# Adaptive layer norm, chunked retention and a two-expert mixture on one core: twelve full blocks between the last batches' steps, deeper output rings and another order inside a slot

## The chip, the cores and the metric

The kernel runs on one core of a Trainium2 chip. The metric is device time in microseconds of one execution, on the same inputs; lower is better. All data are float32.

## The reference

`x` is 16 batches of 512 tokens with 128 features. Six modulation rows per batch come from `silu(c) @ wmod`. Then:

```python
h = layernorm(x) * (1 + ca) + sa
x = x + ga * (h + (alpha * reads(h, W_write, decay)) @ W_read.T)      # retention, 2 heads of 64, causal, decaying
h = layernorm(x) * (1 + cb) + sb
x = x + gb * moe(h)
# moe, per token: the two best of 8 experts by h @ router_w.T, softmax of the two logits as weights,
# out = sum over the two of weight_e * (gelu(h @ w1[e].T + b1[e]) @ w2[e].T + b2[e])
```

The kernel computes the retention in chunks of 128 tokens with a state carried from chunk to chunk. The experts have 256 hidden features.

## The kernel before

**Batches in slots.** The first part goes over the 16 batches in slots `s`. In slot `s` the engines work on up to four batches at once: `a = s` (normalize, transpose, values, keys, scores, state updates), `b = s - 1` (reads, mix, residual, second statistics), `c = s - 2` (second normalization turned, router and turned rows), `e = s - 3` (routing and places). POOL scatters batch `s - 4`. The order on each engine is written out by hand in its loop over `s`, and semaphores join the engines. On PE one slot is `reads(b)` (L460, L466), `turn_xhat2(c)` (L403 into bank 7), `values(a)` (L420), `turn_keys(a)` (L426), `mix(b)` (L475, L476), `scores(a)` (L435), `updates(a)` (L446), `route_and_turn(c)` (L499), `ranks(e)` (L488, L490), `gate_mix` and `turn_xhat` of the next batch (L518, L403). The first eight slots also transpose four pieces of expert weights (L526). ACT normalizes (L629) and copies banks out; DVE does statistics, `scale_keys` (L839), the residual (L860), `mask_scores` (L844), the states (L853), routing and places.

**The state.** `updates` multiplies three chunks of weighted keys by values, 128 x 128 each, of which only the two 64 x 64 diagonal squares (one for each head) are used. `first_state` on ACT (L662) and `states` on DVE (L853) therefore work on one head's square at a time.

**Sorting by pair.** Each token has one of 28 pairs of experts. `route` and `places` find its row in a DRAM tensor `region`, where each pair has a stretch of its own (14 stretches, filled from both ends), and POOL scatters the row (normalized features, residual, gate, two weights, token number) there by an indirect DMA (L1155). When all is scattered, each pair's rows are cut into blocks of 128 with a partial one, its tail.

**Blocks.** There are 91 blocks in a fixed order: 28 tails first, one for each pair, and then 63 full ones, which a table names. `block_table` on DVE makes that table from the counts, PE transposes it, and DVE copies it to integers (`table_u`); PE, DVE and SP load its entries into registers. For a tail the first layer reads its pair's weights in place (`w1b`); for a full block SP loads a record (`rec`) of both experts' first-layer weights from DRAM, where the slots stored 28 of them. SP's order is four rows' loads (`blk`, L391), then four records eight blocks ahead (L374), each behind the hidden layer of the block 12 before, since `rec` has CR = 12 buffers.

One block is on PE `turn_block` (L581), `first_layer` (L593) and `second_layer` (L601), on ACT a copy (L778) and four Gelus (L792), on DVE two bias steps (L1089, L1093), two adds (L1100, L1105) and `finish` (L1111), on POOL `gate` (L1233) and the indirect `store` (L1242). PE's loop at step `i` does `turn_block(i + 3)`, `first_layer(i + 2)`, `second_layer(i)`. POOL's loop does `gate(i)`, `store(i - 1)`. The rings are BR = 16 rows, OR = 4 outputs, 2 for `y_b` and `f_b`.

**Between the two parts.** PE and ACT run slots up to `s = 18`; the last two hold only the pieces of the last batches. DVE then makes the table, PE fills time with matmuls of the identity (`keep_busy`, L408), and SP waits for all scatters before the first row is loaded:

```python
                for k in range(RR):
                    sp.wait_ge(scattered[k], 16 * NC * len(range(k, B, RR)))
                for i in range(0, BLOCKS, 4):
```

## Time and profile before

| what | us |
|---|---|
| median of 3 runs | 399.81 (398.03 to 400.52) |
| the profiled execution's own time | 401.07 |
| its span, first to last instruction | 399.0 |
| busy: PE, DVE, ACT, POOL | 354.9, 296.1, 262.0, 255.7 |

The span is what the rows are measured in; what the own time has beyond it lies around the program. A busy time is the sum over an engine's instructions, with several in flight counted once. Lines are those of the kernel before; a row `x8` stands for eight instructions in one piece. A bracket at the end of a row is the engine's idle time before it, with what ended it.

### The profile page before, as it was taken

What the parts mean: (1) busy time and instruction counts of PE and PEld (TensorE: products, weight loads), DVE (VectorE), ACT (ScalarE), POOL (GpSimd) and SP (SyncE); (2) the same over time, 40 slices, a digit from 0 to 9 for tenths busy, and PEclk for the clock granted to TensorE, in tenths of its full rate; (3) what the DMA queues carried; (4) which work ended last, traced back from release to release, by engine and by line L of the source; (5) the groups of instructions that cost most, each with busy time, mean ns of one, the idle gap of its engine ahead of it and who ended that gap; (6) DMA issues with size and microseconds to landing.
All of it is one profiled execution on the core that took longest, in us unless ns stands there. A gap on an engine that the chain in (4) does not pass through costs nothing.

```text
span 399.0 us, 11334 instructions
## 1 busy us (share of the span) xinstructions
PE 354.9 (89%) x3181; PEld 336.7 (84%) x3181; DVE 296.1 (74%) x1358; ACT 262.0 (66%) x818; POOL 255.7 (64%) x375
## 2 busy tenths in 40 slices
PE   7789999999999999955989999998999999989950
PEld 6678888888888888854879999998998989989940
DVE  4676888888899999875417888777777767767850
ACT  7758888888888888645037667766666656656720
POOL 6422267767677777667406777768776867767770
PEclk9999999999999999995769999999999999999995
DMA  6264589999898698945393579569888988879000
GB/s 186 82 195 134 133 170 158 143 180 253 178 219 233 186 242 217 192 88 202 120 283 91 148 221 278 183 178 274 275 268 261 274 262 242 270 227 293 6 0 0
DMA packets 60556, 75.24 MB, mean 189 GB/s; under 512 B 7336, under 2 KB 47856, under 8 KB 60496
## 3 DMA queue, kind: packets, MB, share of 16 engines
q1 hardware_dynamic: 53488, 56.69, 56.4%
q0 software_dynamic: 7008, 17.84, 13.3%
q8 instruction: 27, 0.44, 0.5%
q14 instruction: 33, 0.27, 0.2%
HBM read 46.28 MB, written 29.07 MB: 189 GB/s over the span
## 4 chain that ended last, share of the span: by engine, by line
PE 66%; DMA 9%; ACT 7%; issue 6%; POOL 4%; DVE 3%; SPq 2%; POOLq 0%; DVEq 0%; ACTq 0%
PE bank L593 16%; PE bank L601 15%; DMA blk<-region 7%; PE bank L403 4%; PE bank L420 4%; PE bank L435 4%; PE bank L475 4%; PE bank L476 4%; ACT xhat L629 3%; PE bank L499 3%; PE bank L446 3%; POOL region L1155 3%; PE bank L581 3%; PE bank L466 2%; PE bank L460 2%
## 5 line engine op out<-in xcount | busy, mean ns | idle before, releaser
L1242 POOL DMA_INDIRECT out<-o_b,blk x91 | 91.8, 1009 | 35.6 <-issue 31.9
L601 PE MATMUL bank<-w2t,g 128*128 (+1 forms) x728 | 96.1, 275 | 0.2 <-DVE y_b L1105 0.2
L601 PEld LDWEIGHTS bank<-w2t,g 128*128 128x128 f32 x728 | 88.6, 192 | 0.4 <-issue 0.4
L1155 POOL DMA_INDIRECT region<-rows,slots x64 | 69.1, 1079 | 17.4 <-issue 16.2
L792 ACT ACTIVATE g<-bank,rec 128x128 f32<-128x128 f32 x252 | 71.7, 375 | 1.6 <-PE bank L601 1.6
L778 ACT ACTIVATE ht<-bank 128x128 f32<-128x128 f32 x91 | 25.3, 278 | 70.8 <-PE bank L581 70.8
L593 PE MATMUL bank<-ht,rec 128*128 128x128 f32 x504 | 66.7, 275 | 0.2 <-issue 0.2
L1100 DVE SCALAR_TENSOR_TENSOR y_b<-bank,blk,u_b 128x128 f32<-128x128 f32 x91 | 31.9, 350 | 41.5 <-DVE u_b L1089 23.5
L593 PEld LDWEIGHTS bank<-ht,rec 128*128 128x128 f32 x504 | 61.2, 192 | 0.4 <-issue 0.4
L1233 POOL TENSOR_TENSOR f_b<-y_b,blk 128x128 f32<-128x128 f32 x91 | 42.2, 464 | 24.3 <-DVE y_b L1105 21.9
L1089 DVE TENSOR_SCALAR u_b<-b_rows,blk 128x128 f32 (+1 forms) x91 | 45.1, 495 | 9.8 <-issue 5.8
L1141 POOL TENSOR_SCALAR var_eps<-moments 128x4 f32<-128x4 f32 x32 | 7.6, 237 | 53.2 <-DVE moments L827 52.9
L1144 POOL TENSOR_TENSOR rstd<-var_eps,minus_half 128x4 f32<-128x4 f32 x32 | 33.4, 1043 | 2.7
L792 ACT ACTIVATE g<-bank,w1b 128x128 f32<-128x128 f32 x112 | 31.9, 374 | 1.7 <-PE bank L593 1.7
L581 PE MATMUL bank<-ident,blk 128*128 128x128 f32 x91 | 26.0, 286 | 7.2 <-DMA blk<-region 7.1
L593 PE MATMUL bank<-ht,w1b 128*128 128x128 f32 x224 | 32.2, 291 | 0.0
L1093 DVE SCALAR_TENSOR_TENSOR u_b<-b_rows,blk,u_b 128x128 f32<-128x128 f32 x91 | 31.7, 348 | 0.0
L1105 DVE SCALAR_TENSOR_TENSOR y_b<-bank,blk,y_b 128x128 f32<-128x128 f32 x91 | 31.4, 345 | 0.0
L593 PEld LDWEIGHTS bank<-ht,w1b 128*128 128x128 f32 x224 | 29.7, 207 | 0.1
L629 ACT ACTIVATE xhat<-rows,shift,rstd 128x128 f32<-128x128 f32 x64 | 26.2, 481 | 3.6 <-DVE shift L833 3.6
L403 PE MATMUL bank<-ident,xhat 128*128 128x128 f32 x128 | 21.1, 289 | 6.9 <-ACT xhat L629 6.9
L1111 DVE TENSOR_TENSOR o_b<-f_b,blk 128x128 f32<-128x128 f32 x91 | 25.6, 281 | 2.2 <-POOL f_b L1233 2.0
(172 smaller groups left out, 712.3 us busy)
## 6 DMA issues: line engine op xcount, KB each, us to landing
blk<-region SPq DMA_DIRECT2D x91, 194.0 KB, 3.9
rec<-records SPq DMA_DIRECT2D x63, 258.0 KB, 4.0
records<-w1b SPq DMA_DIRECT2D x56, 129.0 KB
x_in<-in_L_attn_out SPq DMA_DIRECT2D x16, 256.0 KB, 5.5
rows<-gate_rows_dram SPq DMA_DIRECT2D x16, 256.0 KB, 12.8
region<-blank SPq DMA_DIRECT2D x15, 194.0 KB
w_raw<-in_L_ffn_w SPq DMA_DIRECT2D x8, 256.0 KB, 4.5
out<-o_b,blk POOLq DMA_INDIRECT x91
```

The lines of the kernel that those rows point to most:

```text
L403: last = turn(dst[:, i * P:(i + 1) * P], src[:, i * P:(i + 1) * P], ident[:])
L581: turn(bank[7 * (i % 2)][:, 0:P], blk[:, i % BR, H2:H2 + P], ident[:]).then_inc(blk_turned, 1)
L593: last = mm(bank[1 + i % 2][:, j * P:(j + 1) * P], w, ht[:, i % 2, :], start=True, stop=True)
L601: last = mm(bank[3 + i % 2][:, (j // 2) * P:(j // 2 + 1) * P], g[:, i % 2, j, :], w, start=(j % 2 == 0), stop=(j % 2 == 1))
L629: last = activation(xhat[:, which, i * P:(i + 1) * P], src(i), ACT.Identity, bias=shift[:, which, i:i + 1], scale=rstd[:, which, i:i + 1])
L792: activation(g[:, i % 2, j, :], bank[1 + i % 2][:, j * P:(j + 1) * P], ACT.Gelu, bias=b).then_inc(g_ready, 1)
L1089: ts(u_b[:, i % 2, :], of_pair(e), blk[:, i % BR, PA:PA + 1], None, ALU.mult).then_inc(u_ready, 1)
L1100: stt(out=y_b[:, i % 2, :], in0=bank[3 + i % 2][:, 0:P], scalar=blk[:, i % BR, PA:PA + 1], in1=u_b[:, i % 2, :], op0=ALU.mult, op1=ALU.add ...
L1144: nc.gpsimd.tensor_tensor(rstd[:, which, :], var_eps[:, which, :], minus_half[:], ALU.pow).then_inc(ln_rstd[which], 1)
L1155: nc.gpsimd.indirect_dma_start(region, bass.IndirectOffsetOnAxis(slots[:, n % RR, i:i + 1], 0), row(n)[:, i, :], None).then_inc(scattered[ ...
L1233: nc.gpsimd.tensor_tensor(f_b[:, i % 2, :], y_b[:, i % 2, :], blk[:, i % BR, GATE:GATE + P], ALU.mult).then_inc(f_gated, 1)
L1242: nc.gpsimd.indirect_dma_start(out_rows, bass.IndirectOffsetOnAxis(blk[:, i % BR, TOKEN:TOKEN + 1].bitcast(U32), 0), o_b[:, i % OR, :], No ...
```

## The change

- The 91 blocks now are 12 full ones (EARLY), 28 tails and 51 full ones. The early ones are cut from the first ten batches (FILLED) alone: in slots 13, 14 and 15 DVE makes a table of its own from the counts of that moment, which PE turns and DVE copies to `early_u` at the end of slot 15. SP then waits for the scatters of ten batches, and loads three times four rows and four records, before it waits for the tails.
- The slot loops of PE, ACT and DVE end at `s = 16`. What the last two batches still need stands between the first blocks by hand: `turn_xhat2(15)` behind the first layers of blocks 0 and 1, `ranks(14)` and `route_and_turn(15)` behind block 0's second layer, `ranks(15)` behind block 2's; `weights_of`, `modulated_h2` and `copy_h2` on ACT, `route` and `places` on DVE likewise. The full table is made in pieces between the blocks 4 to 22 on DVE, with the early blocks of each pair taken off. `keep_busy` ahead of the blocks goes.
- Second layers use banks 6 and 3 in place of 3 and 4, block turns 0 and 5 in place of 0 and 7. `second_layer(0)` waits for the last residual, `second_layer(1)` for the places of batch 14.
- BR goes from 16 to 20, OR from 4 to 12, `y_b` and `f_b` from 2 to 6. The gates of blocks 0 to 7 run on DVE. POOL stores six blocks behind its gates at first and one block less every 12; DVE finishes three blocks behind up to block 64, then one. POOL waits for all earlier stores before the first tail's and before the first late block's.
- In a slot: `updates` is six matmuls of 64 columns in and out, one for each head and chunk, into a bank cleared once, so that `first_state` is one activation and `states` two operations of 128 x 128. `scale_keys` moves to ACT as two activations. `turn_xhat2(c)` moves from behind `reads` to between `scores` and `updates`, `modulated_h2(c)` on ACT behind the weights' copy, and `ranks(e)` ahead of `route_and_turn(c)`.

```diff
-        BR, CR, OR = 16, 12, 4
+        BR, CR, OR, YR = 20, 12, 12, 6
+    EARLY, FILLED = 12, 10
+    REST = EARLY + NP
+    GATED, SETTLED = 8, 64
...
+                sp.wait_ge(early_ready, 1)
+                for k in range(RR):
+                    sp.wait_ge(scattered[k], 16 * NC * len(range(k, FILLED, RR)))
                 sp.wait_ge(records_stored, 16 * 2 * NP)
+                for i in range(0, EARLY, 4):
+                    load_rows(i)
+                    load_records(i)
...
                     for i in range(NC - 1):
-                        last = mm(bank[5][:, i * P:(i + 1) * P], wk_g[:, i * P:(i + 1) * P], z[:, i, :],
-                                  start=True, stop=True)
+                        for h in range(H):
+                            half = slice(h * DH, (h + 1) * DH)
+                            own = slice(i * P + h * DH, i * P + (h + 1) * DH)
+                            last = mm(bank[5][half, own], wk_g[:, own], z[:, i, half], start=True, stop=True)
...
-                for s in range(B + 3):
+                for s in range(B + 1):
...
+                def scale_keys(n):
+                    act.wait_ge(keys_turned, n + 1)
...
+                    for h in range(H):
+                        half = slice(h * DH, (h + 1) * DH)
+                        last = activation(chunks(wk_g[:])[:, :, half], chunks(bank[0][:, 0:3 * P])[:, :, half], ACT.Copy,
+                                          scale=wk_decay[:, h:h + 1])
...
+                    if s == FILLED + 5:
+                        look_up(10)
+                        addresses(13, early_made)
...
-                for i in range(BLOCKS + 1):
-                    if i < BLOCKS:
-                        gate(i)
-                    if i >= 1:
-                        store(i - 1)
+                first = 2
+                for i in range(first):
+                    store(i)
+                for i in range(GATED, BLOCKS):
+                    gate(i)
+                    upto = i - max(2 if i <= SETTLED else 1, 6 - (i - GATED) // 12)
+                    for k in range(first, upto + 1):
+                        store(k)
+                    first = max(first, upto + 1)
```

PE in a slot without weights, before, from the reads (L460) to the routing matmuls and ranks (L488):

```order
L460 MATMUL bank<-rk_g,state 128x128 x3
L466 MATMUL bank<-kept,z 64x128 x8
L403 MATMUL bank<-ident,xhat 128x128 x4
L420 MATMUL bank<-wwt,h_t 128x128 x4
L426 MATMUL bank<-ident,h_t 128x128 x3
...
L435 MATMUL bank<-h_t 128x128 x8
L446 MATMUL bank<-z,wk_g 128x128 x3
L499 MATMUL bank<-route_w,h 128x136 x4
L488 MATMUL bank<-hot,below 128x140
```

The same stretch now (left out are the eight matmuls of the mix, in both):

```order
L503 MATMUL bank<-rk_g,state 128x128 x3
L509 MATMUL bank<-kept,z 64x128 x8
L459 MATMUL bank<-wwt,h_t 128x128 x4
L465 MATMUL bank<-ident,h_t 128x128 x3
...
L474 MATMUL bank<-h_t 128x128 x8
L439 MATMUL bank<-ident,xhat 128x128 x4
L490 MATMUL bank<-z,wk_g 64x64 x6
L533 MATMUL bank<-hot,below 128x140
...
L544 MATMUL bank<-route_w,h 128x136 x4
```

The transposes of the second normalization stand behind the scores, the updates are six of 64 x 64, and the routing comes after the ranks.

PE between the last slot and the blocks, before: routing of batch 14 and transposes of batch 15, its routing, the filling matmuls, the table, the first block.

```order
L499 MATMUL bank<-route_w,h 128x136 x4
...
L403 MATMUL bank<-ident,xhat 128x128 x4
...
L499 MATMUL bank<-route_w,h 128x136 x4
...
L408 MATMUL bank<-ident 128x128 x24
L575 MATMUL bank<-ident,table 32x128
L408 MATMUL bank<-ident 128x128 x8
L581 MATMUL bank<-ident,blk 128x128 x2
L593 MATMUL bank<-ht,w1b 128x128 x4
```

Now, from the routing of batch 14 (first row) to that of batch 15 (last row):

```order
L544 MATMUL bank<-route_w,h 128x136 x4
...
L626 MATMUL bank<-ident,blk 128x128 x2
L639 MATMUL bank<-ht,rec 128x128 x4
L626 MATMUL bank<-ident,blk 128x128
L639 MATMUL bank<-ht,rec 128x128 x4
L439 MATMUL bank<-ident,xhat 128x128 x4
...
L626 MATMUL bank<-ident,blk 128x128
L639 MATMUL bank<-ht,rec 128x128 x4
...
L544 MATMUL bank<-route_w,h 128x136 x4
```

Three block turns and two first layers stand ahead of batch 15's transposes, and a first and a second layer between these and its routing; nothing fills time.

POOL behind the last scatters (L1316, once twelve of them in a row in both kernels), now; before, a gate and a store alternate from the start.

```order
L1316 DMA region<-rows,slots 116608x388 x12
L1403 DMA out<-o_b,blk 8192x128 x2
L1394 TENSOR_TENSOR f_b<-y_b,blk 128x128
L1403 DMA out<-o_b,blk 8192x128
L1394 TENSOR_TENSOR f_b<-y_b,blk 128x128
```

Two stores come ahead of POOL's first gate, which is block 8's.

## Rows read from the trace of the kernel before

**Rows 1.** The page: span, costly groups, DMA issues with us to landing.

```profile
span 399.0 us, 11334 instructions
...
L1155 POOL DMA_INDIRECT region<-rows,slots x64 | 69.1, 1079 | 17.4 <-issue 16.2
...
blk<-region SPq DMA_DIRECT2D x91, 194.0 KB, 3.9
```

**Rows 2.** Windows: us, busy of PE, PEld, DVE, ACT, POOL, clock, DMA share, GB/s.

```profile
140.00:150.00 10.00, 9.42 (x96) 8.66 (x96) 9.29 (x55) 8.10 (x22) 7.33 (x10) 1.00 0.96 241
180.00:190.00 10.00, 5.48 (x29) 4.98 (x30) 5.82 (x51) 5.21 (x15) 7.69 (x10) 0.51 0.53 195
240.00:250.00 10.00, 10.00 (x92) 10.00 (x91) 8.35 (x27) 6.92 (x27) 7.81 (x11) 1.00 0.95 291
```

**Rows 3.** Timeline of one slot: start, us, engine, line, operation.

```profile
141.31 0.91 PE L460 MATMUL bank<-rk_g,state 128*128 128x128 f32 x6 [0.58 <-issue]
...
142.14 1.09 PE L466 MATMUL bank<-kept,z 128*64 128x128 f32 x16
...
143.17 0.66 PE L403 MATMUL bank<-ident,xhat 128*128 128x128 f32 x4
...
145.52 1.47 POOL L1155 DMA_INDIRECT region<-rows,slots  x1 [0.20 <-issue]
...
145.91 0.55 DVE L839 TENSOR_TENSOR wk_g<-bank,wk_decay 128x384 f32<-128x384 f32 x1
...
146.87 0.69 DVE L860 TENSOR_TENSOR rows<-x_in,bank 128x512 f32<-128x512 f32 x1 [0.23 <-PE bank L476]
...
147.86 0.94 PE L446 MATMUL bank<-z,wk_g 128*128 128x128 f32 x6
...
148.83 0.45 ACT L662 ACTIVATE state<-bank 64x64 f32<-64x64 f32 x2 [1.16 <-PE bank L446]
...
149.97 1.18 DVE L853 SCALAR_TENSOR_TENSOR state<-state,chunk_decay,bank 64x64 f32<-64x64 f32 x4
...
151.25 0.91 PE L460 MATMUL bank<-rk_g,state 128*128 128x128 f32 x6 [0.58 <-issue]
```

**Rows 4.** Chain of waits: two slots with weights, and the last scatter.

```profile
91.41 1.64 ACT xhat L629 x4
...
101.75 1.64 ACT xhat L629 x4
...
195.00 2.67 DMA region<-rows,slots
```

**Rows 5.** Timeline from the last batch's reads to the block loop.

```profile
171.12 0.91 PE L460 MATMUL bank<-rk_g,state 128*128 128x128 f32 x6 [1.34 <-DVE state L853]
...
181.30 1.12 PE L403 MATMUL bank<-ident,xhat 128*128 128x128 f32 x4 [4.31 <-ACT xhat L629]
...
191.14 1.07 DVE L1051 TENSOR_TENSOR runs<-runs 128x28 f32<-128x28 f32 x5
...
205.88 1.80 PE L593 MATMUL bank<-ht,w1b 128*128 128x128 f32 x8
```

**Rows 6.** Timeline of the blocks, and the last store.

```profile
242.43 0.14 PEld L581 LDWEIGHTS bank<-ident,blk 128*128 128x128 f32 x1
...
242.76 1.01 POOL L1242 DMA_INDIRECT out<-o_b,blk  x1 [0.40 <-issue]
...
244.32 0.15 PEld L581 LDWEIGHTS bank<-ident,blk 128*128 128x128 f32 x1
...
271.62 0.52 POOL L1233 TENSOR_TENSOR f_b<-y_b,blk 128x128 f32<-128x128 f32 x1
...
273.38 0.47 POOL L1233 TENSOR_TENSOR f_b<-y_b,blk 128x128 f32<-128x128 f32 x1
...
389.00 0.97 POOL L1242 DMA_INDIRECT out<-o_b,blk  x1 [0.30 <-issue]
```

**Rows 7.** Waits: engine and line, releaser, us in total, times, longest.

```profile
PE bank L581 <- DMA blk<-region: 7.1, 8, 2.5
```

397 lines of the change are left out of this document (260 added, 137 removed).

## The prediction

> **What bounds the kernel now.** I read the windows of 10 us first, then the timeline of one slot, then the stretch between the last slot and the first block, then the blocks. The reader is to see four stages.
>
> Slots: in 140 to 150 PE is busy 9.42 of 10 us, DVE 9.29, ACT 8.10, at clock 1.00 [rows 2]. One slot is 9.94 us, from the reads of one batch at 141.31 to those of the next at 151.25 [rows 3]. The cycle that closes there has two legs. PE goes from the reads (L460) to the end of the mix, which lets DVE's residual start at 146.87: 5.56 us, with the transposes L403 of the batch before inside it. DVE goes from the residual through masking (L844) to the last of four state updates (L853, 1.18 us), which lets the next reads start: 4.38 us [rows 3]. In the eight slots that also turn weights the period is 101.75 - 91.41 = 10.34 us, and the chain there goes over ACT's xhat of 1.64 us, for which the same L403 waits [rows 4].
>
> Drain: the reads of the last batch start at 171.12, its transposes L403 only at 181.30 [rows 5], and the last scatter, issued at 195.00, lands 2.67 us later [rows 4]. Nothing else is there for PE: in 180 to 190 it is at 5.48 us and clock 0.51 [rows 2]. The block loop gets going with the first layer at 205.88, still at 1.80 us [rows 5].
>
> Blocks: PE is full (10.00 of 10 [rows 2]) and takes 244.32 - 242.43 = 1.89 us a block [rows 6]. POOL does a gate and a store in 1.76 us when it is behind (271.62 to 273.38) [rows 6]. So PE is the bound and POOL is 7% below it. PE's waits for row loads are 7.1 us in 8 cases, the longest 2.5 [rows 7]; that one is the first block's, so 4.6 lie inside the loop.
>
> End: the last store ends at 389.97 [rows 6], the span is 399.0 [rows 1], so 9.0 us follow it.
>
> **Part 1: the slots.** updates becomes six 64-wide matmuls, scale_keys (0.55 us, L839) goes from DVE to ACT as two activations, first_state two to one, the state updates four to two, and turn_xhat2 moves from ahead of values to behind scores. So both legs of the cycle shrink: the DVE leg by something between 0 and half of 1.18, taken as 0.45; the PE leg by the transposes, about 0.5 of their 0.66 [rows 3]. The old cycle would be 9.0 us. Next is PE itself: 9.42 per 10 is 9.36 a slot, less what updates saves, between nothing and half of its 0.94 (the reads, 64 columns wide, issue sixteen matmuls in 1.09, the full-width updates six in 0.94 [rows 3]). Next ACT: 8.05 a slot, plus two reads of PSUM (0.45 by the two of L662 [rows 3], at most 0.82 by half of the four in 1.64 [rows 4]), less 0.2 of first_state: 8.3 to 8.7 and its waits. Queued behind scale_keys on ACT are the routing weights, the next xhat and modulated_h2, for which the routing matmuls of PE wait; that costs PE some 0.3 a slot. I take 9.25 us, a gain of 0.65 to 0.7, and the same where weights are turned: 15 x 0.65 = 9.7 us. Bounds: 0 and 14.
>
> DVE has 9.24 - 0.55 - 0.45 = 8.2 a slot left. The early table adds 5, 6 and 13 small dependent operations in the slots 13, 14 and 15, ahead of the residual. Five such take 1.07 us [rows 5], so 1.1, 1.3 and 2.7 us against a slack of 1.0 each: about 2 stays, and I take 2.5 since the slack is not all ahead of the residual. The reads of batch 15 then start at 171.12 - 9.7 + 2.5 = 163.9.
>
> **Part 2: the drain.** In the last slot the order on PE is unchanged up to the transposes of batch 15. These come 10.2 us after the reads (171.12 to 181.30 [rows 5]), so at 174.1. Everything for two first blocks must be there by then. early_ready comes when DVE ends slot 15, about 165.5; SP then loads registers, for which I choose 1 us, and issues four rows and four records. A row load lands in 3.9 us [rows 1], the first record some 2 us behind it, so 170.5 and 173. Turns, ht copies, the Gelu table load on ACT and the first layers of blocks 0 and 1 then lie beside the wait for batch 15's normalization and cost nothing; if the first record came later than 173, each us would count in full. The early table's own turn on PE waits for DVE operations that stand ahead of the same slot's residual, so 0. The block loop's first layer (block 2) starts at about 175.0, against 205.88. That is 30.9 us earlier, and by far the largest term.
>
> **Part 3: the block loop.** It still has 91 blocks: 12 early, 28 tails, 51 full ones. Before, it took from 205.88 to the last store's end at 389.97, 184.1 us. Changes:
> - ranks of two batches and one routing move in: +1.8 on PE.
> - the tails wait for the last scatter. ranks of batch 15 come behind block 2, at 182.5; DVE's places are five operations of 0.2; POOL needs four scatters of 1.08 + 0.25 us [rows 1], to 189.3. In that time 12 x (199 + 264 KB) of early rows and records and twelve scatters of 0.8 MB in total 2.4 MB move; 8 MB at 291 GB/s (the rate of 240 to 250 [rows 2]) is 27 us from 166 on, so the landing is 193 to 195 and the first tail row at 198. PE turns block 12 in iteration 9, due at 195: +3.5. Bounds 0 and 8.
> - DVE in the first 23 iterations gets two routings and two places (some 30 operations of 0.2, 6 us), eight gates of 0.3 and 29 table operations of 0.21, together some 14 us, an estimate. It had 8.35 of 10 [rows 2], a slack of 0.3 a block, so 23 blocks give 7. PE's own additions and waits cover most of the other 7: +1.5, bounds 0 and 5. The added wait of block 1's second layer for places of batch 14 belongs here: behind it on PE stands the whole loop, and DVE gets there about when PE does.
> - POOL: the gates of blocks 0 to 7 are DVE's, so POOL can scatter until 189.3. Then stores 0 and 1, and gate 8, ready at about 197. From there 83 x 1.76 + 6 stores alone x 1.33 + two waits for stores landed (2.67 each [rows 4]) = 159 us, ending at 356, before the 364 that PE sets: 0. The deeper y, f and o rings hide these waits and bring nothing to a PE that was full.
> - late row loads: records are still loaded behind the hidden layer of a block 12 back, ahead of the rows in SP's queue, but only 39 of 51 blocks are left in that regime: -1.0.
> - the first block ran at a low clock, 1.80 for one layer [rows 5]: -0.9.
> Sum 184.1 + 1.8 + 3.5 + 1.5 - 1.0 - 0.9 = 189.0, so the last store ends at 175.0 + 189.0 = 364.0 and the span at 373.0.
>
> The profiled execution took 401.07 us, 2.07 more than its span, and the median of the runs is 399.81, 1.26 less. 373.0 + 2.07 = 375.1, and 375.1 x 399.81 / 401.07 = 373.9. I predict 374 us.
>
> **Rivals.**
> *Slots do not shorten.* 30.9 becomes 21.2 and the time 384. For: DMA has a share of 0.96 in 140 to 150 [rows 2], a shorter slot asks for more a microsecond; ACT's queue is longer. Against: nothing in a slot waits for a transfer now, PE waits for DVE. A drain of PE between forms of matmul would do the same: if each of the two new changes of form costs a matmul's tail of about 0.25, it is 0.5 x 15 = 7.5 us, and 381. The Trainium skill (TensorEngine Tiling, Key Properties) says that changing the tiling mode drains TensorE; the sixteen 64-wide matmuls of the reads in 1.09 us [rows 3] show no gap larger than that.
> *The clock falls.* If PE's waits around 170 to 175 and 195 put it at the lower level (0.51 in 180 to 190, after the old drain's idle time [rows 2]), each of the two layers of a block costs about 0.9 more (1.80 against half of 1.89 [rows 5, 6]), 1.7 a block and 20 us for twelve: 394. The waits here are 1 to 3 us with matmuls between, shorter than before. The Trainium skill (TensorE: Matmul & The Clock Gate, HAM oscillation) warns of just such idle gaps in front of bursts; the 0.51 agrees that it happens here.
> *The change doesn't do what it says.* SP is in order: the gate rows of batch 15 wait for the scatter of batch 10, and all records must be stored, ahead of the first early load. If that comes 12 us late, blocks start at 187: 386.
> *Better than forecast.* Tails in time, no DVE debt, no late waits: 374 - 3.5 - 1.5 - 3.6 = 365.
> *Slower.* POOL becomes the bound of the blocks. With up to twelve stores under way an issue could take what the longest scatter shows, 1.47 [rows 3]; with a gate of 0.52 and a gap of 0.40 [rows 6] that is 2.39 a block: 197 + 83 x 2.39 + 6 x 1.87 + 5.3 = 412, span 421, time 422. It makes the kernel slower from (390 - 197 - 11 - 5) / 83 = 2.13 a block on. Against: 1.76 when behind.
>
> **Chances.** Forecast 0.60 (its own range 366 to 381), slots not shorter 0.14, clock 0.07, late early loads 0.08, better 0.08, slower 0.03. The range 362 to 386 holds the forecast, the better case and most of the first and third rival. Faster by over 1% (what a measurement here can tell): all but the last and a still worse clock case, 0.95; within 1% 0.02; slower 0.03.
>
> **What would show it.** Right: periods between reads of 9.1 to 9.4 us; transposes of batch 15 near 174; no window below 5 us of PE and none near 0.5 clock between 160 and 210; twelve block turns before the first tail row lands near 198; POOL pairs at 1.9 or less; 1.89 us a block at the end. Wrong: PE waiting for DVE's y_b over more than 5 us in the early blocks, POOL without a gap while PE waits for f_b, or a first block behind 180.

## The result, and the profile after

The changed kernel took 386.89 us (median of four runs, 384.01 to 389.22), the kernel before on the same chip 400.16; the ratio is 0.967 (95% interval 0.957 to 0.976). That is 13.3 us less, where 26 were forecast. The profiled execution took 388.98 us with a span of 387.3.

The execution falls into three stretches between marks that every timeline has: the reads of batch 1, those of batch 15 (the last), the first layer of block 2, the end of the last store. All lengths of stretches in this text are differences of these starts in the profiled execution.

| | slots (reads of batch 1 to 15) | drain (to block 2's first layer) | blocks (to the last store's end) | end |
|---|---|---|---|---|
| before | 141.6 | 34.8 | 184.1 | 9.0 |
| forecast (163.9, 175.0, 364.0; batch 1 taken at before's 29.53) | 134.4 | 11.1 | 189.0 | 9.0 |
| changed kernel | 142.1 | 21.75 | 184.7 | 9.1 |

So the slots gained nothing (7.7 us worse than forecast), the drain half of what it should (10.65 worse), and the blocks were 4.3 better. Together 14.05 of the 14.3 by which the span differs from the forecast 373.0; start and end are the rest.

The page of the changed kernel: busy times, the queues of instructions, DMA issues with us to landing (answering to [rows 1]).

```profile
span 387.3 us, 11409 instructions
...
PE 345.9 (89%) x3214; PEld 325.3 (84%) x3214; DVE 283.2 (73%) x1349; ACT 265.6 (69%) x834; POOL 252.7 (65%) x367
...
q8 instruction: 28, 0.46, 0.5%
...
blk<-region SPq DMA_DIRECT2D x91, 194.0 KB, 3.8
...
x_in<-in_L_attn_out SPq DMA_DIRECT2D x16, 256.0 KB, 7.1
rows<-gate_rows_dram SPq DMA_DIRECT2D x16, 256.0 KB, 13.9
```

The windows of the changed kernel (columns as in [rows 2]):

```profile
140.00:150.00 10.00, 9.38 (x103) 8.41 (x101) 7.96 (x53) 8.34 (x23) 7.04 (x9) 1.00 0.80 178
150.00:160.00 10.00, 8.00 (x77) 6.79 (x75) 8.63 (x52) 7.33 (x20) 7.46 (x10) 1.00 0.76 210
...
180.00:190.00 10.00, 2.16 (x8) 1.73 (x9) 3.15 (x24) 2.09 (x6) 5.30 (x7) 0.55 0.99 366
190.00:200.00 10.00, 10.00 (x72) 9.85 (x71) 3.71 (x29) 6.25 (x24) 1.12 (x2) 0.77 0.90 331
200.00:210.00 10.00, 10.00 (x91) 9.80 (x90) 8.87 (x41) 6.82 (x29) 7.83 (x8) 1.00 0.45 169
```

In 150 to 160 PE is at 8.00 where it should be full, and 180 to 190 is the hole that was to vanish: PE 2.16, clock 0.55, while the DMA engines are at 0.99 and move 366 GB/s. From 190 to 210 PE is at 10.00.

One slot that nothing disturbs, in the timeline (answering to [rows 3]):

```profile
122.03 0.83 PE L503 MATMUL bank<-rk_g,state 128*128 128x128 f32 x6
...
125.57 0.73 ACT L730 ACTIVATE wk_g<-bank,wk_decay 128x192 f32<-128x192 f32 x2
...
128.17 0.66 PE L439 MATMUL bank<-ident,xhat 128*128 128x128 f32 x4
128.76 0.57 PE L490 MATMUL bank<-z,wk_g 128*64 128x64 f32 x12
...
130.29 0.72 DVE L925 SCALAR_TENSOR_TENSOR state<-state,chunk_decay,bank 128x128 f32<-128x128 f32 x2
...
131.38 0.83 PE L503 MATMUL bank<-rk_g,state 128*128 128x128 f32 x6
```

It takes 9.35 us where [rows 3] had 9.94, and a slot with weights 9.79 where it was 10.33. The updates are twelve half matmuls in 0.57 (six in 0.94 before), the states 0.72 (1.18), the scaled keys on ACT 0.73. In this slot no row of PE has a bracket any more: it waits for nothing. But five of the fourteen periods were longer, 10.94 to 11.99 us (one of them, of 10.94, is mostly the early table: the same slot takes 10.30 in again). The timeline of PE at three of them:

```profile
70.55 0.63 PE L439 MATMUL bank<-ident,xhat 128*128 128x128 f32 x4 [2.01 <-issue]
71.01 0.85 PE L503 MATMUL bank<-rk_g,state 128*128 128x128 f32 x6
71.79 1.98 PE L509 MATMUL bank<-kept,z 128*64 128x128 f32 x16
...
96.32 0.55 PE L465 MATMUL bank<-ident,h_t 128*128 128x128 f32 x3 [1.28 <-issue]
...
154.54 0.38 PE L465 MATMUL bank<-ident,h_t 128*128 128x128 f32 x2
156.28 0.27 PE L465 MATMUL bank<-ident,h_t 128*128 128x128 f32 x1 [1.35 <-issue]
```

"Issue" says that the profile shows nothing it waited for; the last one even stands between two transposes of one group, where the program has no wait. The three stops are 4.64 us. The first also cost clock: PE was granted 0.83 in 70 to 80, the same reads took 1.98 in place of 1.09, and that slot 11.30, another 1.5.

The drain, in the timeline of SP and PE:

```profile
174.04 5.22 SPq L411 DMA_DIRECT2D blk<-region  x4
...
179.85 2.26 SPq L402 DMA_DIRECT2D rec<-records  x4
...
184.14 0.82 PE L626 MATMUL bank<-ident,blk 128*128 128x128 f32 x2 [6.53 <-DMA blk<-region]
...
188.67 2.05 PE L639 MATMUL bank<-ht,rec 128*128 128x128 f32 x8 [3.71 <-DMA rec<-records]
...
190.72 1.91 PE L639 MATMUL bank<-ht,rec 128*128 128x128 f32 x8
...
192.43 1.06 PE L439 MATMUL bank<-ident,xhat 128*128 128x128 f32 x4
...
193.49 1.58 PE L639 MATMUL bank<-ht,rec 128*128 128x128 f32 x8
```

The first early row was asked for at 174.04 and turned at 184.14, ten us later; its record took 8.68. In the loop a row lands in 3.8. What stands ahead of these loads in SP's queue are the gate rows of the last batches, of which the page of before has

```profile
rows<-gate_rows_dram SPq DMA_DIRECT2D x16, 256.0 KB, 12.8
```

The last batch's transposes came at 192.43, behind both early first layers. SP's chain ahead of this is one of transfers: the last record, issued at 158.09, landed at 173.26, 13.09 us after its issue ended, and early_u was copied from 172.64 to 172.91.

The blocks: PE's waits from 195 on (us in total, times, longest; answering to [rows 7]).

```profile
PE bank L626 <- DMA blk<-region: 3.1, 5, 1.0
```

### The profile page after: what moved, and what is told of

Same layout as the page of the kernel before. It is cut to its first block, busy times and chain, and to the rows that moved or that the text cites. A ratio compares the mean times of both kernels' runs of the same rounds, so it can differ in the third digit from the quotient of the medians.

```text
span 387.3 us, 11409 instructions
## 1 busy us (share of the span) xinstructions
PE 345.9 (89%) x3214; PEld 325.3 (84%) x3214; DVE 283.2 (73%) x1349; ACT 265.6 (69%) x834; POOL 252.7 (65%) x367
## 3 DMA queue, kind: packets, MB, share of 16 engines
q0 software_dynamic: 7008, 17.84, 13.7%
## 4 chain that ended last, share of the span: by engine, by line
PE 59%; SPq 16%; DMA 12%; ACT 5%; issue 4%; DVE 1%; POOLq 0%; POOL 0%; DVEq 0%; ACTq 0%
PE bank L639 17%; PE bank L651 16%; SPq L356 10%; DMA blk<-region 6%; DMA records<-w1b 3%; PE bank L459 3%; PE bank L439 3%; PE bank L626 3%; PE bank L509 3%; PE bank L474 3%; PE bank L544 2%; DMA rec<-records 2%; PE bank L518 2%; PE bank L519 2%; SPq L346 2%
## 5 line engine op out<-in xcount | busy, mean ns | idle before, releaser
L1316 POOL DMA_INDIRECT region<-rows,slots x64 | 69.4, 1084 | 28.3 <-issue 15.6
L639 PE MATMUL bank<-ht,rec 128*128 128x128 f32 x504 | 69.2, 282 | 4.0 <-DMA rec<-records 3.7
L639 PEld LDWEIGHTS bank<-ht,rec 128*128 128x128 f32 x504 | 63.5, 198 | 4.4 <-issue 4.4
L1394 POOL TENSOR_TENSOR f_b<-y_b,blk 128x128 f32<-128x128 f32 x83 | 39.0, 470 | 9.7 <-DVE y_b L1224 7.6
L1208 DVE TENSOR_SCALAR u_b<-b_rows,blk 128x128 f32 (+1 forms) x91 | 38.7, 425 | 8.4 <-issue 6.7
L1212 DVE SCALAR_TENSOR_TENSOR u_b<-b_rows,blk,u_b 128x128 f32<-128x128 f32 x91 | 34.0, 374 | 1.0 <-issue 0.2
L1235 DVE TENSOR_TENSOR o_b<-f_b,blk 128x128 f32<-128x128 f32 x91 | 27.3, 302 | 4.3 <-POOL f_b L1394 4.2
L639 PE MATMUL bank<-ht,w1b 128*128 128x128 f32 x224 | 29.6, 275 | 0.0
L639 PEld LDWEIGHTS bank<-ht,w1b 128*128 128x128 f32 x224 | 27.2, 192 | 0.0
L931 DVE TENSOR_TENSOR rows<-x_in,bank 128x512 f32<-128x512 f32 x16 | 11.0, 687 | 22.0 <-PE bank L519 22.0
## 6 DMA issues: line engine op xcount, KB each, us to landing
rows<-gate_rows_dram SPq DMA_DIRECT2D x16, 256.0 KB, 13.9
```

The costliest lines, as they stand in the source:

```text
L639: last = mm(bank[1 + i % 2][:, j * P:(j + 1) * P], w, ht[:, i % 2, :], start=True, stop=True)
L1208: ts(u_b[:, i % 2, :], of_pair(e), blk[:, i % BR, PA:PA + 1], None, ALU.mult).then_inc(u_ready, 1)
L1212: stt(out=u_b[:, i % 2, :], in0=of_pair(e), scalar=blk[:, i % BR, PB:PB + 1], in1=u_b[:, i % 2, :], op0=ALU.mult, op1=ALU.add).then_inc(u_ ...
L1316: nc.gpsimd.indirect_dma_start(region, bass.IndirectOffsetOnAxis(slots[:, n % RR, i:i + 1], 0), row(n)[:, i, :], None).then_inc(scattered[ ...
L1394: nc.gpsimd.tensor_tensor(f_b[:, i % YR, :], y_b[:, i % YR, :], blk[:, i % BR, GATE:GATE + P], ALU.mult).then_inc(f_gated, 1)
```

## Experiments

Medians are in us, over all four to six runs of a kernel, with the ratio to the kernel before on the same chip and its 95% interval. The last columns are the three stretches of the profiled execution.

| run | median | ratio | slots | drain | blocks |
|---|---|---|---|---|---|
| slots_only | 391.6 | 0.980 (0.971 to 0.989) | 134.5 | 34.45 | 181.0 |
| early_only | 385.75 | 0.968 (0.963 to 0.973) | 143.9 | 16.8 | 184.3 |
| few_stores | 375.2 | 0.942 (0.937 to 0.947) | 136.1 | 17.3 | 181.9 |
| early_few | 384.5 | 0.960 (0.952 to 0.968) | 143.9 | 15.0 | 185.3 |
| few_nogate | 373.5 | 0.934 (0.926 to 0.941) | 136.5 | 14.1 | 183.35 |
| few_busy | 375.0 | 0.937 (0.929 to 0.944) | 137.0 | 16.4 | 182.8 |
| rec_first | 382.2 | 0.956 (0.948 to 0.963) | 137.1 | 21.0 | 183.9 |
| rec_rr6 | 379.6 | 0.955 (0.945 to 0.965) | 137.5 | 13.9 | 183.2 |
| old_rr6 | 386.7 | 0.964 (0.959 to 0.970) | 144.4 | 14.7 | 185.4 |
| halves | 382.2 | 0.956 (0.949 to 0.963) | 136.2 | 15.5 | 191.0 |
| late_pairs | 393.8 | 0.985 (0.978 to 0.992) | 135.85 | 16.1 | 201.8 |
| late_pairs_rr6 | 392.6 | 0.980 (0.973 to 0.988) | 137.8 | 13.7 | 201.0 |
| late_pairs_norm | 394.8 | 0.984 (0.975 to 0.992) | 136.1 | 15.8 | 204.4 |
| all_halves | 381.8 | 0.956 (0.951 to 0.961) | 135.5 | 16.8 | 188.4 |

### The two parts apart, and the slots' transfers

slots_only is the kernel before with the new inside of the slots:

```diff
-                    if c is not None:
+                    if c is not None and a is None:
                         turn_xhat2(c)
...
                         scores(a)
+                        if c is not None:
+                            turn_xhat2(c)
                         updates(a)
```

(with the half-width updates, the two states and the keys on ACT). early_only is the changed kernel with these edits taken back.

> The kernel before with the changed slots alone (six half-width updates, one first_state, two states, keys scaled on ACT, the new order), no early blocks. Theory A: the slots do shorten, by about 0.55 us each, unless PE is stopped for something outside the slot; then the reads of the last batch start at 163 to 166 and the time is 392 to 395. Rival: PE, now nearly full, is stopped now and then by itself, as in the changed kernel (five slots of 11 us), and the gain is eaten here too: reads of the last batch at 170 to 172, time 398 to 401.

> The changed kernel with the slots' inside as before (full-width updates, keys scaled on DVE, old order); early blocks and deep rings stay. If the slots' new inside brings nothing in the end, the reads of the last batch are at 172 to 175 and the time is 386 to 390, as with it. If the new inside is worth its 8 us also here, 394 to 397. If it even harms, below 384.

slots_only took 391.6 us, just under the 392 to 395 that were expected. Taken by their medians the two contradict each other. Alone, the new inside is worth 7.1 us in the slots (141.6 to 134.5; reads of the last batch at 164.35). Beside the early blocks it seems worth nothing: 385.75 without it, 386.9 with it. The stretches tell more. early_only has 143.9 in the slots, 2.3 more than before, the price of the early table on DVE, but only 16.8 in the drain. The changed kernel, run once more (again, below), has 136.9 and 21.35: seven us gained in the slots and 4.5 given back in the drain; in its first profile, stops of PE took the rest. The next two runs leave out transfers: 27 of the 28 records are never stored, and every full block uses the one that is (the loads stay, their contents do not), so only their times are of use:

```diff
-                        for p in range(min(3 * n - 18, NP), min(3 * n - 15, NP)):
-                            store_record(p)
+                        if n == 6:
+                            store_record(0)
...
-                        sp.dma_start(rec[:, m % CR, :], records[bass.ds(which[k], 1), :, :].rearrange("a p r -> p (a r)")
+                        sp.dma_start(rec[:, m % CR, :], records[0:1, :, :].rearrange("a p r -> p (a r)")
```

> The changed kernel storing one record in place of 28, and loading that one for every full block (so full blocks use one pair's first-layer weights; the loads and their size stay). If PE's stops in the slots and the late loads of the first blocks come from the transfers of the slots, of which the record stores are 7.2 MB: no PE stop over 1 us, reads of the last batch at 163 to 166, first first layer near 176, time 372 to 377. If the stops are PE's own: reads at 170 to 172, first layer near 184, time 381 to 386.

> The early blocks with the slots' inside as before, and only one record stored (as in few_stores, which has the new inside: full blocks use one pair's first-layer weights). Theory A: the new inside is worth its 0.55 us a slot wherever PE is not stopped, and the stops come from the transfers; then this is 6 to 8 us slower than few_stores, 381 to 383, while with all stores the two insides were equal. Rival: the new inside brings nothing beside the early blocks (the early table's operations on DVE eat it): 374 to 377.

| median, us | all 28 records stored | one stored |
|---|---|---|
| old inside | 385.75 | 384.5 |
| new inside | 386.9 | 375.2 |

By these medians the two effects do not add: with the old inside the stores cost 1.2 us, and the slots take 143.9 with or without them; with the new inside they cost 11.7. The four were measured on different chips; in ratios to before the costs are 0.008 and 0.024, some 3 and 10 us, and only the second pair's intervals lie apart. By the profiles of the new inside, whose spans differ by 14.2 us, 6.0 are in the slots (142.1 and 136.1), 4.45 in the drain (21.75 and 17.3) and 2.8 in the blocks. The changed kernel's profiled execution took 388.98 us, near the top of its 384.01 to 389.22; against again the slots differ by 0.8 and the drain by 4.0, so the drain's part came twice and most of the slots' part once.

The drain's part may follow from the slots': the less time there is between what the slots asked for and the early loads, the more of it is still under way. From the end of the last store's issue to the start of the first early row's it is 18.7 us in early_only, 14.6 in again and 11.9 in the changed kernel, with drains of 16.8, 21.35 and 21.75. That fits; no run varies this time alone. PE's waits between 30 and 165, first early_only, then the changed kernel, then few_stores:

```profile
PE bank L498 <- issue: 5.1, 9, 0.7
PE bank L438 <- ACT xhat L681: 2.0, 6, 0.3
```

```profile
PE bank L465 <- issue: 2.6, 2, 1.4
PE bank L439 <- issue: 2.0, 1, 2.0
```

```profile
PE bank L503 <- issue: 0.6, 2, 0.3
```

The old inside has nine short waits ahead of its reads, in nine of fourteen slots: there DVE's states close the cycle, and PE has slack. The new inside has next to none, and in the changed kernel PE is stopped for 4.6 us. few_stores came as the first reading expected: no stop over 1 us, the last reads at 164.81, 375.2 us. early_few missed its range on the long side: its profiled execution also began 4.2 us later than that of few_stores (first reads at 32.87 and 28.70), which nothing in the edit explains, and old_rr6's did too; the 7.8 us between the slots (143.9 and 136.1) are what the expectation was about.

### What PE stops for

The stops of the changed kernel came back in other kernels at the same pieces of work. PE's stops in again (the changed kernel once more), rec_rr6 and few_busy:

```profile
68.91 0.63 PE L439 MATMUL bank<-ident,xhat 128*128 128x128 f32 x4 [0.34 <-issue]
...
92.50 0.55 PE L465 MATMUL bank<-ident,h_t 128*128 128x128 f32 x3 [0.56 <-issue]
```

```profile
68.73 0.63 PE L445 MATMUL bank<-ident,xhat 128*128 128x128 f32 x4 [1.16 <-issue]
...
80.67 0.81 PE L515 MATMUL bank<-kept,z 128*64 128x128 f32 x10 [0.27 <-issue]
```

```profile
81.04 0.81 PE L513 MATMUL bank<-kept,z 128*64 128x128 f32 x10 [0.82 <-issue]
```

Ahead of the transposes before the reads of batch 5, at the seventh of sixteen matmuls in the reads of batch 6, ahead of the key transposes after the reads of batch 7. With the one inside the key transposes after batch 13 (the changed kernel at 156.28) and one between the fourth and fifth routing matmul after batch 10 (rec_first, 0.40), these are all places at which PE was stopped in the slots: five, in ten of the thirteen profiles with the new inside and no matmuls added ahead of the slots (the three without are few_stores, late_pairs and all_halves). Not counted are waits of 0.29 us ahead of some reads, which come in the same slots whatever the stops. In order of time they are number 1219, 1473, 1730, 2498 and 3009 (from 0) of the 7,170 instructions that the trace has of PE, weight loads and register instructions among them: 254, 257, 768 and 511 apart, multiples of 256 within 2. The page has an instruction queue, q8, with 28 packets and 0.46 MB, 16.4 KB each, one for every 256 of PE's instructions. The Trainium skill (Runtime: NRT & Kernel Launch, Instruction fetch mechanics) says that an engine's instructions come in blocks of 16 KiB, 256 instructions, by a DMA queue of their own, and that crossing into the next block is "mostly hidden". The row on q8 agrees with the size of the blocks; whether it is hidden here is what the next runs ask. They put more matmuls of the identity at PE's start, 32 for shift, 16 and 48 for the others:

```diff
-                keep_busy(8)
+                keep_busy(8 + 32)
```

(The expectations count batches and instructions one slot too low; these five are the places meant, and the new ones lie one slot later as well.)

> The changed kernel with 32 more matmuls of the identity at PE's start, 64 instruction pairs, so that all later PE instructions stand 128 places further on. In the kernels so far PE's stops without a wait stood at a few places, again and again: ahead of the transposes before the reads of batch 4, ahead of the seventh of the sixteen 64-wide matmuls in the reads of batch 5, ahead of the key transposes after the reads of batch 6; in PE's compiled order these are the 1003rd, 1257th and 1514th instruction, 256 apart within 3. Theory: PE waits there for the next 16 KB of its own instructions, which come late when the transfers are busy. Then none is left at these places, and what stops there are stand inside the mix after the reads of batch 3 (near the eighth of sixteen), in the scores after the reads of batch 4 (near the fourth or fifth of sixteen), ahead of the updates after the reads of batch 5. Rival: the places belong to the work done there (an operand that comes late and is not shown); then the stops stay at the same three operations. Time within 3 us of the changed kernel's 386.9.

> The changed kernel with 16 more matmuls of the identity at PE's start: all later PE instructions stand 64 places further on. If PE waits for the next 16 KB of its instructions, what stops there are stand inside the four transposes behind the scores (after the reads of batch 3), inside the ranks (after the reads of batch 4), at the last of the four transposes ahead of the reads of batch 6 or at these reads; none at the three old places. If the places belong to the work, they are the old three.

> The same with 48 matmuls, 192 places. By instruction loads: near the third or fourth of the sixteen 64-wide matmuls in the reads of batch 3, near the fifth of the eight value matmuls after the reads of batch 4, near the eleventh of the sixteen in the mix after the reads of batch 5. By the work: the old three places.

> The changed kernel once more, beside the two shifted ones on the same chip: stops, where there are any, at the three old places (ahead of the transposes before the reads of batch 4, at the seventh of the sixteen in the reads of batch 5, ahead of the key transposes after the reads of batch 6), by either theory; their lengths may differ from 2.01, 0 and 1.28 us.

again has its stops at two of the old places, 0.34 and 0.56, and took 381.88 us in its one run. shift (388.9, ratio 0.973, 0.962 to 0.984), shift64 (392.4, one run) and shift192 (392.1, one run) have no such stop in the slots at all, neither at the old places nor at the forecast ones; their times are longer by the added matmuls at the start and by later waits. By themselves these three runs decide little: none of the stops came, neither where the work would have them nor where the count would, three profiles without the shift had none either, and the shifted programs also reach their slots 3 to 9 us later.

The traces decide it, since they have q8's packets one by one. Around the first stop of the changed kernel, in 66 to 70:

```profile
q8 instruction: 1, 0.02, 1.6%
```

This packet ended at 68.97, and PE went on at 70.55. The packets at the other two stops ended at 94.91 and 154.87, and PE went on at 96.32 and 156.28. In all 17 stops at the five places, in ten profiles, PE goes on 1.27 to 1.60 us after the end of a packet, and it is always the packet that belongs to this place of the count (the fourth for 1219, the sixth for 1730, the eleventh for 3009). Where PE ran through such a place in the slots, the packet had ended at least 1.30 us before. With 128 and 64 instructions ahead (shift, shift64) the packets were there at least 3.46 us before they were needed, with 192 (shift192) 1.56. So PE waits here for its own next 256 instructions, and the shifted programs had no stop because the packets came in time. With the old inside they also came in time, at least 3.56 us ahead (before, early_only, early_few, old_rr6): there was no stop for its slack to hide. A packet starts at most 278 instructions before the place; that of the first stop started only 7 before. Why it starts so late at these places, and less often elsewhere, is open.

How much the record stores have to do with it is a matter of degree. The sums of the stops are 4.64, 0.90, 1.46, 1.43 and 0.34 us in the five profiles with the new inside and all records stored (the changed kernel, again, rec_first, rec_rr6, slots_only), 1.75 in the mean, and 0, 0.82, 0.54, 0.35, 0, 2.42, 0.27 and 0 in the eight with one record or eight experts stored (few_stores, few_busy, few_nogate, halves, late_pairs and its two variants, all_halves), 0.55 in the mean. The two ranges overlap: a tendency, not more.

### What the early loads wait for

rec_first asks for the early loads block by block:

```diff
                 for i in range(0, EARLY, 4):
-                    load_rows(i)
-                    load_records(i)
...
+                    for k in range(4):
...
+                        sp.dma_start(rec[:, j, :], records[bass.ds(which[k], 1), :, :].rearrange("a p r -> p (a r)")
...
+                        sp.dma_start(blk[:, j, :], region[bass.ds(at[k], P), :]).then_inc(blk_loaded[j], 16)
```

> The changed kernel with the early loads issued block by block (a record, then a row, twelve times) in place of four rows, four records, three times. If the first blocks were late because their records stand behind four rows in the queue, the first first layer starts at 182 to 185 in place of 188.7 and the time falls by 3 to 6 us, to 381 to 384. If they were late because the transfers as a whole are slow there (everything that was asked for shares the bandwidth), the first layer stays at 187 to 190 and the time at 386 to 389.

The first layer came at 183.50 and the time is 382.2, as the first theory said, but not for its reason: the drain is 21.0, only 0.7 shorter, and the 5 us are in the slots, where this execution had fewer stops (again, without the edit, has 381.88 and a drain of 21.35). The early rows still took 8.5 us (median) to land. few_nogate, otherwise as few_stores, leaves out the gate rows of the last two batches, which stand ahead of them in SP's queue:

```diff
-                    load_gates(n - 2)
+                    if n - 2 < B - 2:
+                        load_gates(n - 2)
```

> few_stores without the loads of the gate rows of batches 14 and 15 (their tokens take the gates of batches 9 and 10). These stand ahead of the first early row in SP's queue and land in 9 us. If the early rows are late because they stand behind them, the first block's turn comes 2.5 to 4 us earlier (at 170 to 171.5 in place of 174.1), the first layers 2 to 4 us, and the time is 371 to 373. If the burst of early rows and records itself makes 8 to 10 us of each landing, turns and first layers stay within 1 us and the time at 374 to 376.

The drain of few_stores and of few_nogate in their timelines:

```profile
163.77 0.36 SPq L346 DMA_DIRECT2D rows<-gate_rows_dram  x1
...
167.40 2.23 SPq L411 DMA_DIRECT2D blk<-region  x4
...
174.09 0.45 PE L626 MATMUL bank<-ident,blk 128*128 128x128 f32 x1 [3.40 <-DMA blk<-region]
...
177.29 2.04 PE L639 MATMUL bank<-ht,rec 128*128 128x128 f32 x8 [0.87 <-DMA rec<-records]
```

```profile
168.53 2.78 SPq L412 DMA_DIRECT2D blk<-region  x4
...
172.04 0.31 PE L627 MATMUL bank<-ident,blk 128*128 128x128 f32 x1
...
175.61 2.05 PE L640 MATMUL bank<-ht,rec 128*128 128x128 f32 x8 [2.37 <-DMA rec<-records]
```

With the gate rows ahead the first row is turned 6.7 us after SP asked for it, without them 3.5. Counted from the last reads (164.81 and 166.32) the first turn comes at 9.3 and 5.7, the first layer at 12.5 and 9.3: 3.2 to 3.6 us. The time, 373.5, is 0.5 above the 371 to 373 that were expected, and its interval overlaps that of few_stores; the earlier first row is what the run shows. The gate rows are 128 x 4 pieces of 512 bytes, took 13.9 us to land in the changed kernel and 9.3 (median) even without the stores. late_pairs_rr6 (below) keeps them but loads them one batch earlier, and turns its first row 8.4 us after the last reads, where late_pairs does at 10.8. The Trainium skill (DMA: Bandwidth & Descriptors, Two DMAs through the same engine are not ordered) says that within one queue of one DMA engine descriptors start in order, though pipelined; the rows fit, but they don't tell a place in a queue from a share of the engines' time.

few_busy fills PE's idle time ahead of the first blocks:

```diff
+                fill(18)
                 pe.wait_ge(early_ready, 1)
                 turn_block(0)
+                fill(6)
...
+                    if i == 0:
+                        fill(4)
```

> few_stores with matmuls of the identity in PE's idle time ahead of the first blocks (18, 6 and 4), so that the clock does not fall there. If the low clock of the first layers (2.04, 1.91, 1.59 us against 1.06) costs its time, block 2's first layer starts 2 to 3 us earlier and the time is 372 to 373.5. If PE's first layers wait for their records anyway, and what they lose is hidden, it stays at 375.

The clock stayed at 1.00 in 170 to 190 and the first layers took 1.13 us each in place of 2.04, 1.91 and 1.59, but the median is that of few_stores (in ratio to before 0.937 for 0.942, with overlapping intervals): the drain is 0.9 shorter and the blocks 0.9 longer. The low clock there is what a wait leaves behind, and here costs nothing that can be told from the noise.

rec_rr6 puts three edits together in a complete kernel: the early loads block by block, six buffers for the batches' rows (so that the gate rows are loaded one batch earlier) and one transfer for each record's store. old_rr6 does so with the old inside:

```diff
-        XR, RR = 4, 5
+        XR, RR = 4, 6
-        BR, CR, OR, YR = 20, 12, 12, 6
+        BR, CR, OR, YR = 16, 12, 12, 6
...
-                    for side, e in enumerate(PAIRS[p]):
-                        sp.dma_start(records[p, :, side * SIDE:(side + 1) * SIDE], w1b[:, e, :]).then_inc(records_stored, 16)
+                    a, b = PAIRS[p]
+                    sp.dma_start(records[p].rearrange("p (a r) -> p a r", a=2),
+                                 w1b[:, a:b + 1:b - a, :]).then_inc(records_stored, 16)
```

> The changed kernel, complete, with the loads of the early blocks one by one (as rec_first), six buffers for the batches' rows (16 for the blocks' rows), and one transfer for a pair record's two halves in place of two. If the early loads were late because of their order and of the gate rows ahead of them, the two gains add: block 2's first layer 17 to 19 us after the reads of the last batch in place of 21, time 379 to 381. If what is late is set by the sum of the bytes asked for, it stays at 381 to 383.

> rec_rr6, complete, with the slots' inside as before (as early_only). With all record stores the two insides gave the same (385.75 and 386.9), and the old one agreed within 0.6 us over its runs, since PE's waits for DVE took up what stops there were. If the ordering of the early loads is worth its 5 to 7 us here too, 379 to 381 with a narrow spread; if the new inside is worth something once the early loads are in order, 382 to 386.

The drain falls to 13.9 us (21.75 before the reordering; 17 to 19 were expected) and the time to 379.6, as expected; its runs spread from 374.5 to 386.2. old_rr6 has the short drain too, 14.7, but 144.4 in the slots, and its profiled execution began 4.2 us later: 386.7. That is 0.7 above the rival's 382 to 386 and far from the other theory's 379 to 381. By the stretches the rival holds: with the early loads in order the 7 us of the new inside (144.4 to 137.5) are no longer given back in the drain. By the ratios to before (0.964 and 0.955) the intervals overlap. rec_rr6, all_halves (381.8), halves and rec_first (382.2 both) have the lowest medians among the complete kernels with several runs; the intervals of all four overlap that of the changed kernel (0.957 to 0.976), so they are likely but not surely faster than it.

### Cheaper records in a complete kernel

The slots of halves store the eight experts' weights, 1.0 MB, and an early block loads two of them; the 28 pair records for the late blocks are stored later, behind the early loads and among the tails (halves) or behind the rows of blocks 24 to 35 (late_pairs). all_halves has no pair records; every full block loads two halves.

```diff
+                        for e in range(min(2 * n - 12, E), min(2 * n - 10, E)):
+                            sp.dma_start(experts[e, :, :], w1b[:, e, :]).then_inc(experts_stored, 16)
...
+                for p in range(8):
+                    store_record(p)
```

> The changed kernel, complete, with other records for the early blocks: slots store the eight experts' weights (1.0 MB in place of 7.2), an early block loads its two halves and then its row, block by block, and the 28 pair records are stored behind the early loads, among the tails, where no record is needed yet. If the slots' transfers are the cause of PE's stops and of the late first blocks, it comes near few_stores: reads of the last batch at 163 to 166, time 374 to 378. Rival: the stores now collide with the tails' rows and the outputs, and PE waits there for rows: 381 to 388.

> As halves, but the 28 pair records are stored after the rows of blocks 24 to 35 have been asked for (8, 12 and 8 of them), not ahead of the first tails. If in halves it was these stores that made the first tail rows late (PE at 5.85 of 10 us in 200 to 210, 4.2 us of wait for one row), this has no such wait: the block loop takes 182 to 184 us in place of 191, the time is 374 to 377. If it was the early blocks' own transfers (three loads a block), the wait for the first tail stays and the time is 380 to 383.

> As late_pairs, with six buffers for the batches' rows in place of five (and 16 in place of 20 for the blocks' rows, for space), so that the gate rows of the last two batches are loaded one batch earlier and don't stand ahead of the first early row. If the first early row waits behind them, the first block's turn comes 2 to 4 us earlier against the reads of the last batch than in late_pairs, the time is 1 to 3 us less. If the burst itself is slow, or the shorter ring of block rows costs, no gain or a loss of 1 to 3 us.

> As late_pairs, with the second normalization of the last batch ahead of the first blocks' copies on ACT, and its transposes ahead of the first block's turn on PE. If the wait of the last batch behind the late early blocks costs (its xhat starts 3 us after its shift is there), the last scatter and the tails come 3 to 5 us earlier; where PE then waited for tails, 1 to 3 us are gained. If the early blocks cover the last batch, nothing changes (within 1 us), or the first block loses the 1 us of the transposes.

> The changed kernel, complete, with no pair records at all: the slots store the eight experts' weights (1.0 MB in place of 7.2), and every full block, early or late, loads two halves; early ones block by block. If the slots' and the loop's transfers were the cause, the reads of the last batch stand at 164 to 166, block 2's first layer near 180.5, the loop takes 182 to 184 us and the time is 373 to 376. Rival: three loads a block, at 0.46 us of SP each, with three table loads of 0.5 us for four blocks are 7.1 us in 7.6; SP falls behind and PE waits for rows or records in the late blocks: 378 to 385.

In all five the slots are as hoped, 135.5 to 137.8, and each loses the gain in the blocks. In halves the stores stand ahead of the first tails: PE is at 5.85 of 10 us in 200 to 210 and waits 4.2 us for one row. late_pairs only moved the collision. SP's queue there:

```profile
215.52 9.08 SPq L358 DMA_DIRECT2D records<-w1b  x16
225.21 1.92 SPq L413 DMA_DIRECT2D blk<-region  x4
227.18 13.56 SPq L358 DMA_DIRECT2D records<-w1b  x24
241.45 1.92 SPq L413 DMA_DIRECT2D blk<-region  x4
243.42 8.55 SPq L358 DMA_DIRECT2D records<-w1b  x16
```

A store holds SP for 0.57 us, four rows for 1.92; the stores alone are 31 us of SP, the rows come late by that, and PE waits 15.7 us in 10 cases. Of its variants late_pairs_rr6 has the shortest drain of all (13.7, against 16.1), but its time is only 1.2 us less, within the intervals; the early normalization (late_pairs_norm) left the drain at 15.8 and brought nothing. all_halves fell to its rival: eight halves and four rows are some 7 us of SP, where four blocks take 7.6, SP also waited 14.7 us for row buffers and 10.1 for record buffers, PE 6.4 for rows in nine cases, and the blocks took 188.4.

## Why the prediction was wrong

**Slots do shorten (Part 1).** The mechanism was right. 9.94 became 9.35 and 10.33 became 9.79, 0.59 and 0.54 a slot where 0.65 to 0.7 was taken, 7.1 us in all over fourteen slots (slots_only) for the forecast 9.7 over fifteen. No gap came at the new changes of form (the half updates start at 128.76, the row of the transposes runs to 128.83), so the 7.5 us that the rival gave to such a drain did not come. The early table on DVE cost 136.1 - 134.5 = 1.7 us beside the new inside, 2.3 beside the old, for 2.5. Net 5.5 for 7.2: a size, 1.7 us.

**"PE itself is next" (Part 1).** This is the first step that failed. The sum took PE's 9.36 us of work, less the updates and plus 0.3 for the routing, as a floor that is reached, and gave no price to a stop of PE itself. The rival "slots do not shorten" named the transfers for it (DMA share 0.96), but argued them away with "nothing in a slot waits for a transfer now". The wait that came was for PE's own instructions, which nothing in [rows 1] to [rows 7] could show: in the old slots they came at least 3.56 us ahead of need. In the profiled execution the stops and what followed cost 142.1 - 136.1 = 6.0 us: 4.64 of stops and 1.5 by the clock after the first. They differ from run to run: again had 0.9, slots of 136.9 us, 2.5 more than forecast, and took 381.88.

**"A row load lands in 3.9 us, the first record some 2 us behind it" (Part 2).** This is the step that failed in every run, and the larger one. 3.9 is the median over 91 loads [rows 1], nearly all in the loop, where little stands ahead of them. For the tails the prediction itself counted 8 MB under way from 166 on, but it let the first row land as if alone; its sign of being wrong, a first block behind 180, came. The first early row stands behind gate rows (13.9 us to land) and beside two scatters. In again, whose slots were nearly clean, counted from the last reads: the first row was asked for at 2.9 (forecast 2.6), turned at 12.3 (6.6), the first layer came at 17.0 (9.1), block 2's at 21.35 (11.1). So 5.4 us are the row, 2.2 more the record, and 2.3 the two first layers with the transposes, that are in the way when all comes late. The rival "SP is in order ... 12 us late, 386" named the place, the gate rows in SP's queue, and nearly the number, at a chance of 0.08, but not the mechanism: it had SP held up, so that the loads are asked for 12 us late. SP asked in time (2.9 us after the last reads in again, 2.3 in the changed kernel, 2.6 forecast); it is the transfers that took long. That its 386 is so near is partly luck. Of the two causes that it named, the gate rows are shown (few_nogate: 3.2 to 3.6 us, where the first layer of again is 7.9 late); the records' landing held SP only 0.35 us beyond the early table in the changed kernel (173.26 and 172.91). The rest of the delay fits the record stores, since the drain is 4.0 to 4.45 us shorter without them, and the early loads' own burst, which no run takes apart.

**Transposes of batch 15 "beside the wait", near 174 (Part 2).** They came at 192.43. The hand-written order puts batch 15 behind blocks 0 and 1 on both ACT and PE, so a late row also delays the last batch. It cost little more: with the normalization in front (late_pairs_norm) the drain was 15.8 against 16.1.

**The block loop (Part 3).** 184.7 for 189.0. The tails' wait of 3.5 did not come: the longest wait for a row was 1.0 us, since the loop itself began 18 us late and the scatters had landed. DVE's debt, +1.5, shows in DVE's 8.87 of 10 us in 200 to 210, but PE is at 10.00 there. With an earlier start (few_stores, block 2 at 182.11) the loop took 181.9, so the additions of 4.9 were too many there too; slots_only, with the old loop, took 181.0 for before's 184.1. POOL never became the bound: PE's longest waits in the loop are those for rows.

**The clock rival.** PE did fall to 0.55, as named, but in front of the blocks and not in twelve of them. In few_busy, without the low clock, nothing measurable was gained.

## To carry to other kernels

The median landing of a transfer belongs to the place where most of them are issued; for a load moved to a new place, read what is queued ahead of it there and how long that takes (the gate rows' 12.8 us stood in the page of before). When a change makes an engine the bound of its stage, ask what else it may wait for that the old trace had no occasion to show, here its own instructions, and look at the spread of the runs as well as at the median. Two changes in one kernel are judged by the four combinations: here the stores cost 1.2 us or 11.7, depending on the other edit, and a stage made shorter gave part of its gain back in the next one.

## What was not expected of the hardware

TensorE stopped for 0.24 to 2.01 us with its operands there, once between two transposes of one group, at five places of its program that are multiples of 256 instructions apart, in ten profiles. Each time it went on 1.27 to 1.60 us after a 16.4 KB packet of its instruction queue had ended; in the programs with 64 to 192 instructions more ahead the packets came in time, and it did not stop. Behind 256 KB of gate rows in 512-byte pieces, which took 9.3 to 15.2 us (medians of the kernels), an early row took 6.7 us to its turn (few_stores), without them 3.5 (few_nogate); 256 KB of x_in took 7.1 and 258 KB records 4.3 in the changed kernel. A stop of 2 us was followed by a granted clock of 0.83 in 70 to 80 and cost 1.5 us more.
